# The first batch's keys and first group's queries in buffers of their own, four slots apart, in an attention and expert kernel

**Profile.** The page is one execution under the profiler, slowest core; times in us unless marked ns, Lnnn a source line. Parts: engine busy times, 40 slices in busy tenths (PEclk is TensorE's granted clock), DMA queues, the critical chain, the costliest instruction groups (busy, mean ns, idle before and its releaser), DMA issues. The chain is left out here.

```text
span 2747.2 us, 86870 instructions
## 1 busy us (share of the span) xinstructions
PE 2609.3 (95%) x38404; PEld 1765.5 (64%) x38469; DVE 2010.7 (73%) x3013; ACT 1713.5 (62%) x2259; POOL 700.3 (25%) x492
## 2 busy tenths in 40 slices
PE   4999999998899999999999999999999999999995
PEld 3566666665566656666666666676666666666664
DVE  5899999999887963334434434339999999999995
ACT  6777767756665664445545545537767767777663
POOL 3111121112888400000000000002343445444313
PEclk8999999999999999999999999999999999999997
DMA  3366565323665322332323322111344434334312
GB/s 104 87 140 140 134 144 144 88 60 95 183 163 157 94 53 72 98 87 78 100 76 90 98 58 79 47 45 43 77 80 103 79 81 95 74 72 92 64 47 37
DMA packets 405417, 251.34 MB, mean 91 GB/s; under 512 B 291432, under 2 KB 369200, under 8 KB 404784
## 3 DMA queue, kind: packets, MB, share of 16 engines
q1 hardware_dynamic: 383536, 203.82, 29.4%
q0 software_dynamic: 21504, 41.96, 7.1%
HBM read 65.32 MB, written 121.63 MB: 68 GB/s over the span
## 5 line engine op out<-in xcount | busy, mean ns | idle before, releaser
L1212 DVE TENSOR_TENSOR arena<-arena 128x1024 bf16<-128x1024 f32 (+1 forms) x1032 | 1216.4, 1211 | 101.0 <-ACT arena L861 97.5
L861 ACT ACTIVATE arena<-pair 128x1024 f32<-128x1024 f32 (+1 forms) x1032 | 1011.5, 1017 | 396.6 <-PE pair L641 392.9
L641 PE MATMUL pair<-qT,kT 64*128 64x512 f16 x6144 | 773.1, 380 | 45.1 <-ACT arena L861 41.6
L660 PEld LDWEIGHTS bank<-vhl,arena 128*128 128x128 bf16 x8192 | 544.6, 99 | 184.1 <-issue 176.9
L660 PE MATMUL bank<-vhl,arena 128*128 128x65 bf16 x8192 | 649.7, 193 | 0.2 <-issue 0.2
L662 PE MATMUL bank<-vhl,arena 128*128 128x64 bf16 x8192 | 647.0, 195 | 0.0
L662 PEld LDWEIGHTS bank<-vhl,arena 128*128 128x128 bf16 x8192 | 548.1, 97 | 7.3
L641 PEld LDWEIGHTS pair<-qT,kT 64*128 64x128 f16 x6144 | 254.8, 94 | 341.9 <-ACT arena L861 81.2
L1261 POOL TENSOR_TENSOR q_small<-q_small,minus_half 128x8 f32<-128x8 f32 x64 | 142.3, 2224 | 1278.5 <-DVE q_small L1119 1278.0
L868 ACT ACTIVATE h_f<-pair,b1T 128x512 f32<-128x512 f32 x320 | 219.0, 684 | 377.2 <-PE pair L685 376.7
L699 PE MATMUL bank<-w_hl,arena 128*128 128x256 bf16 x3840 | 426.9, 273 | 0.4
(11 more groups left out here) (191 smaller groups left out, 1793.8 us busy)
## 6 DMA issues: line engine op xcount, KB each, us to landing
routed_rows<-h_f SPq DMA_DIRECT2D x80, 256.0 KB, 2.9
expert_rows<-att SPq DMA_DIRECT2D x40, 512.0 KB, 2.9
raw<-in_L_ffn_w SPq DMA_DIRECT2D x32, 512.0 KB, 4.1
q_rows<-qhl SPq DMA_DIRECT2D x60, 256.0 KB
o_rows<-o_hl SPq DMA_DIRECT2D x56, 256.0 KB, 2.5
xn_rows<-s_hl SPq DMA_DIRECT2D x16, 512.0 KB, 3.3
out<-in_L_attn_x SPq DMA_DIRECT2D x16, 512.0 KB, 4.2
out<-w_lo POOLq DMA_DIRECT2D x64, 128.0 KB, 3.3
```

Source lines behind the costliest of these rows:

```text
L641: t = nc.tensor.matmul(into, kT[g // BG % 2][rows, k_part, keys], qT[g % 2][rows, h // 2 * 2 + q_part, :], start=(k_part + q_part == 0), s ...
L660: nc.tensor.matmul(bank[:, at:at + DH + 1], p_top[:, s, cols, 1], V[:, kb, 0:DH + 1], start=(kb == 0 and qb == 0), stop=False, skip_group_ ...
L861: nc.scalar.activation(p_f32[:, n % NP, columns(n)], pairs[n % 2][:, columns(n)], ACT.Exp).then_inc(exped, 1)
L1212: nc.vector.tensor_tensor(p_lo[:, n % NP, c], p_f32[:, n % NP, c], p_top[:, n % NP, c, 1], ALU.subtract).then_inc(lowed, 1)
```

**Timings so far.**

| quantity | value |
|---|---|
| median of 3 runs | 2748.58 us (2746.44 to 2753.82) |
| profiled execution | 2748.97 us, span 2747.2 us |
| TensorE matmul busy | 2609.3 us, 95% of the span |
| VectorE busy | 2010.7 us, 73% |
| ScalarE busy | 1713.5 us, 62% |
| GpSimd busy | 700.3 us, 25% |
| mean granted TensorE clock | 0.984 |
| first score matmul of attention | starts at 67.45 us |

**Reference program.**

```python
# x: (4, 2048, 256) f32; 8 heads of 64; one key/value head shared by all query heads
xn = layernorm(x)
# attention branch
z  = layer_norm(xn, norm_g)
q  = l2norm((z @ Wq).split_heads(8) * 16) * 4
k, v = split(z @ Wkv, 2)
k  = l2norm(k) * 4
s  = softmax(q @ k.T) @ v          # per batch of 2048 rows, no mask
s  = layer_norm(s.merge_heads() @ Wout, out_norm_g)
# expert branch: 8 experts, top 2, capacity 2560 rows each
logits = xn @ wr.T
g  = sum over chosen experts e of gate_e * (gelu(xn @ w1[e] + b1[e]) @ w2[e] + b2[e])
out = x + s * silu(g)
```

**Patch.** Keys of groups 0 to 3 get a buffer each for `kv_f`, `k_n` and `khl` (inside the expert weights' buffers, unused then), and the four first query tiles a buffer each for `q_f`, `q_n` and `qhl` (inside the arena, unused then). The waits for the tile ahead are left out for them. Their slots are four apart instead of six, statistics of the first four groups four apart instead of three, and the split of the output weights is placed at slot 30 instead of 7. There are still 42 pre slots, and the work per tile is the same.

```diff
--- before.py
+++ after.py
@@ -163,16 +163,16 @@
     base = [place["scores", first_step(g)] for g in range(NG)]
 
 
-    S_AT = [3 * g for g in range(BG)] + [base[0] + 24 * (g - BG) - 1 for g in range(BG, NG)]
+    S_AT = [4 * g for g in range(BG)] + [base[0] + 24 * (g - BG) - 1 for g in range(BG, NG)]
 
 
     S_SHIFT, S_NORM, S_HI, S_LO, S_STORE, S_TURN, S_LOGITS = [
         [early] * BG + [late] * (NG - BG) for early, late in ((3, 5), (4, 7), (5, 9), (6, 11), (9, 12), (9, 15), (12, 28))]
-    KV_AT = [12 + 6 * g for g in range(BG)]
+    KV_AT = [12 + 4 * g for g in range(BG)]
     KV_AT += [base[g - BG] + 22 for g in range(BG, NG)]
 
     EARLY_K_TURN, EARLY_Q_TURN = 9, 11
-    Q_AT = [12 + 6 * j for j in range(GT)]
+    Q_AT = [12 + 4 * j for j in range(GT)]
     for t in range(GT, NT):
         Q_AT.append(max(base[0] + 1, base[t // GT - 1] + 16 * (t % GT) - 2))
 
@@ -285,7 +285,6 @@
         q_small = sb("q_small", [P, 3, H], F32)
 
         qhl = sb("qhl", [P, H // 2, 2, 2, DH], F16)
-        q_his, q_los = qhl[:, :, 0, :, :], qhl[:, :, 1, :, :]
         xT = sb("xT", [P, 2 * DC, S], F16)
         kT = [sb(f"kT{i}", [P, 2, S], F16) for i in range(2)]
         vhl_row = [sb(f"vhl{i}", [P, KB * VW], BF16) for i in range(2)]
@@ -326,6 +325,30 @@
 
         start_f32 = arena[:, 0:6144].bitcast(F32)
         wr_sb, b1_sb = start_f32[0:E, 0:D], start_f32[0:E * FC, D:D + P]
+
+
+        first_kv = [flat(w2_hl[g // 2], F32)[:, g % 2 * 1024:(g % 2 + 1) * 1024] for g in range(BG)]
+        first_q = [arena[:, 6144 * (j + 1):6144 * (j + 2)].bitcast(F32) for j in range(GT)]
+
+        def kv_of(g):
+            return first_kv[g][:, 0:GT * W].rearrange("p (j n) -> p j n", j=GT) if g < BG else kv_f[:, :, :]
+
+        def kn_of(g):
+            return cut(flat(w1_hi[0], F32), g, [GT, DH]) if g < BG else k_n[:, :, :]
+
+        def khl_of(g):
+            return first_kv[g][:, GT * W:2 * GT * W].bitcast(F16).rearrange(
+                "p (j k a b) -> p j k a b", j=GT, k=2, a=2) if g < BG else khl[:, :, :, :, :]
+
+        def qf_of(t):
+            return first_q[t][:, 0:INNER].rearrange("p (h n) -> p h n", h=H) if t < GT else q_f[:, :, :]
+
+        def qn_of(t):
+            return first_q[t][:, INNER:2 * INNER].rearrange("p (h n) -> p h n", h=H) if t < GT else q_n[:, :, :]
+
+        def qhl_of(t):
+            return first_q[t][:, 2 * INNER:3 * INNER].bitcast(F16).rearrange(
+                "p (a k b n) -> p a k b n", a=H // 2, k=2, b=2) if t < GT else qhl[:, :, :, :, :]
 
 
         att_top = [flat(a, BF16).rearrange("p (j c t) -> p j c t", j=GT, t=2) for a in att]
@@ -402,7 +425,7 @@
 
 
         NPIECE = 3 + 4 * E
-        PIECE_AT = [3, 3, 7] + [W_AT[e] + 3 * k for e in range(E) for k in range(4)]
+        PIECE_AT = [3, 3, 30] + [W_AT[e] + 3 * k for e in range(E) for k in range(4)]
         parts_to = [2, 4, 5] + [6 + p for p in range(4 * E)]
 
         def piece_parts(p):
@@ -548,7 +571,7 @@
                     for k in range(2):
                         for j in range(GT):
                             t = nc.tensor.transpose(view[:, (k * GT + j) * P:(k * GT + j + 1) * P],
-                                                    khl[:, j, k, :, :].rearrange("p a b -> p (a b)"), ident16[:, :])
+                                                    khl_of(g)[:, j, k, :, :].rearrange("p a b -> p (a b)"), ident16[:, :])
                     t.then_inc(k_turned_early, 1)
 
             def prepare_q(t_id):
@@ -578,7 +601,7 @@
                     view = bank.bitcast(F16)
                     for h in range(H):
                         t = nc.tensor.transpose(view[:, h * P:(h + 1) * P],
-                                                qhl[:, h // 2, h % 2, :, :].rearrange("p a b -> p (a b)"),
+                                                qhl_of(t_id)[:, h // 2, h % 2, :, :].rearrange("p a b -> p (a b)"),
                                                 ident16[:, :])
                     t.then_inc(q_turned_early, 1)
 
@@ -783,11 +806,12 @@
             def prepare_kv(g):
                 yield from clock.at(KV_AT[g])
                 act.wait_ge(kv_projected, g + 1)
-                act.wait_ge(k_scaled, g)
-                act.wait_ge(v_split, g)
+                if g >= BG:
+                    act.wait_ge(k_scaled, g)
+                    act.wait_ge(v_split, g)
                 act.wait_ge(s_rstd, g + 1)
                 for j in range(GT):
-                    nc.scalar.activation(kv_f[:, j, :], where["kv", g][:, j * W:(j + 1) * W], ACT.Copy,
+                    nc.scalar.activation(kv_of(g)[:, j, :], where["kv", g][:, j * W:(j + 1) * W], ACT.Copy,
                                          scale=rstd[:, g, 1, j:j + 1]).then_inc(kv_copied, 1)
                 if g < BG:
                     yield from clock.at(KV_AT[g] + EARLY_K_TURN)
@@ -800,20 +824,19 @@
                 yield from clock.at(Q_AT[t_id])
                 bank = where["q", t_id]
                 act.wait_ge(q_projected, t_id + 1)
-                act.wait_ge(q_scaled, t_id)
+                act.wait_ge(q_scaled, t_id if g else 0)
                 act.wait_ge(s_rstd, g + 1)
-                nc.scalar.activation(q_f[:, :, :].rearrange("p h n -> p (h n)"), bank, ACT.Copy,
+                nc.scalar.activation(qf_of(t_id).rearrange("p h n -> p (h n)"), bank, ACT.Copy,
                                      scale=rstd[:, g, 1, j:j + 1]).then_inc(q_copied, 1)
                 if g:
                     yield
-                act.wait_ge(q_lo, t_id)
-                nc.scalar.activation(q_n[:, :, :].rearrange("p h n -> p (h n)"), bank, ACT.Square,
+                act.wait_ge(q_lo, t_id if g else 0)
+                nc.scalar.activation(qn_of(t_id).rearrange("p h n -> p (h n)"), bank, ACT.Square,
                                      scale=rstd[:, g, 1, j:j + 1]).then_inc(q_squared, 1)
                 yield from clock.at(Q_AT[t_id] + (6 if g == 0 else 7))
                 act.wait_ge(q_scaled, t_id + 1)
-                act.wait_ge(q_turned_early, min(t_id, GT))
                 act.wait_ge(q_stored, 16 * (t_id - GT) if t_id > GT else 0)
-                cast(q_his, q_n[:, :, :].rearrange("p (a b) n -> p a b n", b=2)).then_inc(q_hi, 1)
+                cast(qhl_of(t_id)[:, :, 0, :, :], qn_of(t_id).rearrange("p (a b) n -> p a b n", b=2)).then_inc(q_hi, 1)
                 if t_id < GT:
                     yield from clock.at(Q_AT[t_id] + EARLY_Q_TURN)
                     act.wait_ge(q_turned_early, t_id + 1)
@@ -1080,10 +1103,11 @@
             def prepare_kv(g):
                 b, gi = divmod(g, BG)
                 yield from clock.at(KV_AT[g] + 1)
-                k_f, v_f = kv_f[:, :, 0:DH], kv_f[:, :, DH:W]
+                k_f, v_f = kv_of(g)[:, :, 0:DH], kv_of(g)[:, :, DH:W]
+                k_n, khl = kn_of(g), khl_of(g)
                 V = vhl[b % 2][:, gi * GT:(gi + 1) * GT, :]
                 dve.wait_ge(kv_copied, GT * (g + 1))
-                dve.wait_ge(k_lo, g)
+                dve.wait_ge(k_lo, g if g > BG else 0)
                 nc.vector.tensor_tensor(k_n[:, :, :], k_f, k_f, ALU.mult).then_inc(k_sq, 1)
                 if b >= 2:
                     dve.wait_ge(weighed, steps_to(BG * (b - 1) - 1))
@@ -1104,7 +1128,6 @@
                                         ALU.mult).then_inc(k_scaled, 1)
                 twice = k_n[:, :, :].unsqueeze(2).to_broadcast([P, GT, 2, DH])
                 dve.wait_ge(k_scaled, g + 1)
-                dve.wait_ge(k_turned_early, min(g, BG))
                 dve.wait_ge(k_stored, 16 * (g - BG) if g > BG else 0)
                 nc.vector.tensor_copy(khl[:, :, 0, :, :], twice).then_inc(k_hi, 1)
                 dve.wait_ge(k_hi, g + 1)
@@ -1114,19 +1137,19 @@
             def prepare_q(t_id):
                 yield from clock.at(Q_AT[t_id] + (1 if t_id < GT else 2))
                 dve.wait_ge(q_squared, t_id + 1)
-                nc.vector.tensor_reduce(q_small[:, 0, :], q_n[:, :, :], AX, ALU.add).then_inc(q_sum, 1)
+                nc.vector.tensor_reduce(q_small[:, 0, :], qn_of(t_id), AX, ALU.add).then_inc(q_sum, 1)
                 dve.wait_ge(q_sum, t_id + 1)
                 nc.vector.tensor_scalar(q_small[:, 1, :], q_small[:, 0, :], SCALE ** 2 / (SCALE ** 3),
                                         MIN_NORM ** 2 / SCALE ** 3, ALU.mult, ALU.max).then_inc(q_var, 1)
                 yield from clock.at(Q_AT[t_id] + 5)
                 dve.wait_ge(q_rstd, t_id + 1)
-                nc.vector.tensor_tensor(q_n[:, :, :], q_f[:, :, :],
+                nc.vector.tensor_tensor(qn_of(t_id), qf_of(t_id),
                                         q_small[:, 2, :].unsqueeze(2).to_broadcast([P, H, DH]),
                                         ALU.mult).then_inc(q_scaled, 1)
                 yield from clock.at(Q_AT[t_id] + (7 if t_id < GT else 9))
                 dve.wait_ge(q_hi, t_id + 1)
-                nc.vector.tensor_tensor(q_los, q_n[:, :, :].rearrange("p (a b) n -> p a b n", b=2), q_his,
```

(3 more changed lines are left out.)

**Outcome.** The kernel needs nearly the same time, 0.21% less.

The kernel after took 2747.35 us (median of 20 runs, 2743.01 to 2752.01). The kernel before, timed beside it in 20 runs, took 2754.26 us (2746.44 to 2758.71), more than the 2748.58 us of its first three runs. The ratio is 0.9979 with a 95% interval of 0.9971 to 0.9987, which is 5.8 us (3.6 to 8.0) of 2754.

The account below looks back on a forecast made before the run. The prediction took the opening before the first scores at 67.45 us as bound by fixed-order handoffs, with no engine full. Scores 5.5 us earlier, perhaps with 1 to 2 from the clock, gave 2748.6 - 6, predicted as 2742.5 us (2736 to 2749).

Parts of the forecast that it names:

- That what the opening saves moves the end by as much: After the first score matmul at 67.45 us TensorE is nearly full, so any opening saving moves the end equally.
- The level of the time: Whole kernel: 2748.6 - 6, predicted as 2742.5 us, between 2736 and 2749; chance of within 0.3% 0.69.
- Scores near 62 us, 5.5 earlier: End of opening: last query tile squared at 54 to 55 us, then about 8 us to the first scores.
- The changed order of the statistics, worth about 3 us: VectorE, opening: group 0's shift goes ahead of group 1's statistics, so ScalarE normalises group 0 about 3 us earlier.
- Transposes under the next tile's chain: Opening, keys and queries: without shared-buffer waits (such as 0.67 us), one tile's transposes can run under the next tile's chain.
- The room for it: Opening: no engine is full; ScalarE busy 7.8 of 10 us, then 5.2, TensorE about 5, VectorE under 5.
- The output weights' split as a cost in the tail: Opening's tail, strongest opposing case: crowded in-order queues plus this split start scores 2 us later, time 2751.
- A clock that gives 1 to 2 us, or none: Last stretch of opening, clock 0.50 before: staying up across a shorter gap may give 1 to 2 us more, or none.

**Why the prediction was right in its direction and the size of the gain, and wrong in its level and its parts.**

The main cause of the measured outcome is that attention begins earlier. Over two traces each, the first scores start at 67.0 us before and at 59.6 after, 7.4 us less, and the timed ratio of 0.9979 (5.8 us, interval 3.6 to 8.0) holds that. Of the 7.4 us, 4.8 lie ahead of the first keys, that is of the start of ScalarE's copy of them (27.2 to 22.4), and 2.7 between them and the scores (39.8 to 37.1).

- **That what the opening saves moves the end by as much**: borne out within the noise. From first scores to end the kernel before took 2679.8 and 2684.9 us, the one after 2683.3 and 2680.5. In the first pair of traces only 5.5 of 9.1 us reached the end, but the stretches that ate the rest change from one execution of the same kernel to the next: the first eight tiles of the experts' hidden layer took 12.1 and 13.4 us before, 13.7 and 12.1 after. All five timed kernels (the change, two variants of it and two parts alone) follow their first scores, within their intervals, each on the short side by 0.3 to 2.5 us: 12.4 us earlier with the statistics put back to three apart gives 0.9955 of 2754 us and 0.9956 was measured; 7.4 earlier for the change gives 0.9973, and 0.9979 was measured.
- **The level of the time**: the step that failed is the base. The forecast was 2748.6 - 6, that is 2742.5 us, from three runs of before; 20 runs have it at 2754.26, and the kernel after came out at 2747.35. The forecast difference of 6.1 us agrees with the 5.8 measured; the forecast time is 4.9 us too low. Set against the base of 20 runs it would mean 11.8 us saved, twice what was. That the forecast difference agrees is in part luck: as the next points show, the scores came earlier by more than forecast, one part of the change that was to give 3 us costs time beside the others, and one that was to cost gives.
- **Scores near 62 us, 5.5 earlier**: the term was too small. They started at 58.4 and 60.8 us. The last query tile was squared at 48.8 and 51.3 us, not at 54 to 55. The 7.2 us from there to the scores were to grow to about 8 and grew to 8.9 and 8.8, as ScalarE then has six transposed tiles to copy instead of four, and the output weights to cast (1.04 us).
- **The changed order of the statistics, worth about 3 us**: this step failed in the full change. Group 0 was indeed normalised at 8.9 us, and with this part alone the first keys came 2.1 us earlier and the scores at 62.8. But beside the other parts it costs more than it gives: with the statistics put back to three apart the scores started at 54.6 us, and the kernel took 0.9956 of the time of before instead of 0.9979 (intervals 0.9940 to 0.9973 and 0.9971 to 0.9987, which just overlap). The forecast looked at VectorE's order and not at TensorE's, where the transposes of a group now stand behind the projections of the group ahead; three waits for the copies of them come to 9.0 us against 3.1. TensorE's clock fell as well: it was 0.87 and 0.67 from 30 to 40 us in the two traces of the full change and 1.00 with three apart, and the two causes were not taken apart.
- **Transposes under the next tile's chain**: with the statistics three slots apart this is where the time is. From first keys to scores the kernel with buffers of their own alone took 36.5 us, and with keys and queries four apart and the output weights moved as well 30.2. In the full change, 36.1 and 38.2: nearly nothing of the closer spacing is left. The room for it was read a little large: TensorE at about 5 of 10 us and VectorE under 5 holds for 30 to 40 and 60 to 70 us, but between 40 and 60 TensorE was busy for 7.5 and 6.0 and VectorE for 5.1 and 6.8. The buffers alone took 3.3 of 39.8 us off this stretch, more than ScalarE's waits ahead of the squares of three query tiles (0.22, 0.94 and 0.67 us, 1.8 together).
- **The output weights' split as a cost in the tail**: only the cost of the late place was counted, and not that of the early one, which was larger. With the split put back to slot 7, ScalarE stood 3.69 us for its load and the first keys came at 24.9 us instead of 22.4, the scores at 61.8 instead of 58.4 or 60.8. In the kernel before, with statistics three apart, the same cast waited for nothing: it is the new order of the statistics that makes this wait, and the late place that takes it away. In the timed runs alone (0.9990, interval 0.9977 to 1.0003) this part can't be told apart.
- **A clock that gives 1 to 2 us, or none**: left open, and open it stays. Two traces of the kernel after differ by 2.4 us in the start of the scores, with a clock of 0.87 and 0.67 from 30 to 40 us; the second was taken on another chip than most of the runs and the chip of the first is not recorded, so chip and execution are not told apart. In the last stretch ahead of the scores the clock still fell: it is 0.72 from 50 to 60 us in the first of them and 0.62 from 60 to 70 in the second.

So three parts carry the 4.8 us ahead of the first keys: the order of the statistics 2.1 us and the buffers 0.3, each alone, and the output weights about 2.4, as the full change without it shows. Behind the first keys the parts don't add up: the buffers alone took 3.3 us off that stretch, the statistics alone 2.2, and the full change 2.7. What the closer spacing is worth by itself was not run. These figures rest on single traces, and the first scores of two traces of one kernel lie 0.9 us (before) and 2.4 us (after) apart, so they are good to about 2 us.

The Trainium skill, on its page TensorE: Matmul & The Clock Gate, under "Architectural detail", calls ScalarE's and VectorE's queues strict FIFO. The trace agrees: with the output weights' split at slot 7 the load waited for 3.69 us held up a normalisation whose shift VectorE had finished at 14.4 us.

**What to carry to other kernels.**

Where engines work in a fixed order, count for each engine what stands ahead of an item before giving it a later slot: room made on one engine (statistics one slot later) can put an item behind a long one on another, and one part of a change can be a gain alone and a loss beside the rest. Work that nothing needs soon, and that waits for a load, doesn't belong ahead of the first chain. For changes of a few tenths of a per cent take the base from many runs, and judge by the time to a fixed mark (here the first scores), as the stretches after it scatter by more than the change is worth.

**What the runs showed of the hardware that was not expected.**

The granted clock at the same place of the same program differs from one trace to the next. At the start of the experts TensorE had stood idle for 2.64, 3.18 and 3.38 us (before; after, second trace; the change with the output weights' split put back to slot 7) and stayed at 2.4 GHz, and for 2.20, 3.11 and 2.94 us (before, second trace; after; the change with the statistics three apart) and fell to 1.2 GHz for some 3 us, so the idle time just ahead didn't decide it. Whether the chip had a part in it is open: all four kernels traced on one chip fell there, and both traced on another stayed; for the first traces of before and after the chip is not recorded. On one chip alone, 20 executions of the kernel before had mean granted clocks of 0.982 to 0.985 and took 2748.65 to 2761.16 us. At this place and at the end of the experts a fall costs 1.1 to 1.6 us (12.1 against 13.2 to 13.7 us, 30.7 against 32.1), and these two make most of the steps between traces after 1,000 us. There are larger steps ahead of that: the kernel with the buffers alone started its scores 4.0 us ahead of the first trace of before and was 5.7 us behind it at 1,000 us, and the change with the statistics three apart went from 12.9 us ahead to 7.3. What makes those was not tested.

The Trainium skill, on the same page under "HAM oscillation", has bursts of matmuls divided by long waits for a DMA start each time at the low clock. The traces agree that it happens at such a wait (after 2.20 and 3.11 us), but not each time (not after 2.64 and 3.38 us).
